# Softmax weights scaled on GpSimd before the products with the values, transposed two steps behind their scores, instead of scaling the attention output

### Which function is being tuned?

```python
def _mha(s, t, kv_w, q_w, o_w, o_b, mask):      # self attention: s = t = tn
    kv = s @ kv_w
    k, v = jnp.split(kv, 2, axis=-1)
    q = t @ q_w
    k, v, q = (_heads(k), _heads(v), _heads(q))
    scores = jnp.einsum('bhqd,bhkd->bhqk', q, k) * D ** (-0.5)
    scores = jnp.where(mask[:, None] == 0, jnp.float32(-1000000000.0), scores)
    attn = jax.nn.softmax(scores, axis=-1)
    o = jnp.einsum('bhqk,bhkd->bhqd', attn, v)
    o = o.transpose(0, 2, 1, 3).reshape(t.shape[0], t.shape[1], H * D)
    return o @ o_w + o_b

def step(t, p):                                 # one layer
    skv, sq, sow, sob, ckv, cq, cow, cob, w1, b1, w2, b2, pg, pb = p
    tn = _ln(t, norm_g, norm_b)
    t = _mha(tn, tn, skv, sq, sow, sob, tgt_mask) + t
    tn = _ln(t, norm_g, norm_b)
    t = _mha(src, tn, ckv, cq, cow, cob, src_mask) + t
    tn = _ln(t, pg, pb)
    t = t + (jax.nn.relu(tn @ w1 + b1) @ w2 + b2)
    return (t, None)
```

### What was edited?

The chain that spread the reciprocals over the output (`rx`, its transpose, `Rsb`) is taken out. Instead VectorE inverts two columns of sums each step (`invert`), and GpSimd multiplies the two 128x512 tiles of exponentials in place by their broadcast reciprocals; only the second tile of each layer's last step is scaled by VectorE. The transposes run two steps behind their scores rather than one, out of three buffers of `Ms` rather than two. `PV` is copied to `OT` unscaled, the projections come at another step, and the first slot of some later stages is moved by one.

```diff
--- before.py
+++ after.py
@@ -43,7 +43,7 @@
 
 
 
-PROJECTED = 2
+PROJECTED = 3
 
 AFTER = dict(T1=2, CS=3, CE=4, CN=4, CP=5, CO=5, T2=6, F1=7, FO=7, T0=8)
 NEARLY = dict(T1=5, CS=6, CE=8, CN=9, CP=9, CO=11, T2=13, F1=13, FO=14, T0=15)
@@ -51,9 +51,9 @@
 UNDER = dict(T1=5, CS=6, CE=8, CN=9, CP=10, CO=12, T2=15, F1=16, FO=17, T0=19)
 STAGES = (AFTER, NEARLY, MIDDLE, UNDER)
 SLOTS = (dict(T1=1, CS=0, CP=0, CO=1, T2=1, F1=0, F2=0, FO=1, T0=1),
-         dict(T1=0, CS=1, CP=2, CO=1, T2=0, F1=1, F2=1, FO=0, T0=1),
-         dict(T1=0, CS=0, CP=1, CO=0, T2=1, F1=1, FO=0, T0=0),
-         dict(T1=0, CS=0, CP=1, CO=0, T2=0, F1=0, FO=0, T0=1))
+         dict(T1=1, CS=1, CP=2, CO=1, T2=0, F1=1, F2=1, FO=0, T0=1),
+         dict(T1=1, CS=0, CP=1, CO=0, T2=1, F1=1, FO=0, T0=0),
+         dict(T1=1, CS=0, CP=1, CO=0, T2=0, F1=0, FO=0, T0=1))
 HALVED = 2
 CHAIN = ("T0", "T1", "T2", "CS", "CP", "CO", "F1", "F2", "FO", "KB")
 
@@ -107,7 +107,7 @@
 
 def projected_step(g, t):
 
-    return NP * (t + 1) + PROJECTED - (t == tiles_of(g) - 1)
+    return NP * (t + 1) + (PROJECTED if t < tiles_of(g) - 1 else 1)
 
 
 def prompt(g, s, fills):
@@ -285,13 +285,11 @@
         Ks = sb("Ks", [128, 2, 2, NP // 2, 128], F32R)
         Zs = sb("Zs", [128, NQ, 2, 2, 128], F32R)
         V = sb("V", [128, QT, H * HD])
-        Ms = sb("Ms", [128, 2, 2, S])
+        Ms = sb("Ms", [128, 3, 2, S])
         nmax = sb("nmax", [128, 2, 2])
-        rsum = sb("rsum", [128, 2, G, 2])
-        rinv = sb("rinv", [128, 2, G, 2])
-        rx = sb("rx", [128, 2, G, 2, HD])
+        rsum = sb("rsum", [128, 2, 2])
+        rinv = sb("rinv", [128, 2, 2])
         PT = sb("PT", [128, G + 1, 2, QT, 128])
-        Rsb = sb("Rsb", [128, 2, G, 128])
         OT = sb("OT", [128, 2, G, 128])
 
         kvm = sb("kvm", [128, 512])
@@ -362,7 +360,9 @@
         turned = [sem(f"turned{h}") for h in range(2)]
         pt_ready = [sem(f"pt_ready{h}") for h in range(2)]
         pv_done = sem("pv_done")
-        rinv_ready, rx_ready, r_turned, r_copied = sem("rinv_ready"), sem("rx_ready"), sem("r_turned"), sem("r_copied")
+        rinv_ready = sem("rinv_ready")
+        weighed = [sem(f"weighed{h}") for h in range(2)]
+        last_weighed = sem("last_weighed")
         ot_ready = sem("ot_ready")
         projected = sem("projected")
         x_max, x_sub, x_exp = sem("x_max"), sem("x_sub"), sem("x_exp")
@@ -412,6 +412,16 @@
 
         def rest_index(g, t):
             return g * QT + t
+
+        def wait_weighed(eng, m, h):
+
+            g, s = divmod(m, 4 * NP)
+            if h == 0:
+                eng.wait_ge(weighed[0], m + 1)
+            elif s == steps_of(g)[0] - 1:
+                eng.wait_ge(last_weighed, g + 1)
+            else:
+                eng.wait_ge(weighed[1], m + 1 - g)
 
         def all_steps(eng, entry, step):
             for g in range(NG):
@@ -584,16 +594,13 @@
                     add_bias(("T0", g, t), first_sb[:, g // NL, :])
 
             def step(g, s, n, own, fills):
-                if 1 <= s <= own and s % G == 0:
-
-                    k = n // G - 1
-                    pool.wait_ge(rinv_ready, k + 1)
-                    if k >= 2:
-                        pool.wait_ge(r_turned, k - 1)
-                    pool.sem_inc(pool_passed, 1)
-                    pool.tensor_copy(rx[:, k % 2, :, :, :].rearrange("p a h d -> p (a h) d"),
-                                     rinv[:, k % 2, :, :].rearrange("p a h -> p (a h)").unsqueeze(2)
-                                     .to_broadcast([128, 2 * G, HD])).then_inc(rx_ready, 1)
+                if 1 <= s <= own:
+                    m = n - 1
+                    pool.wait_ge(rinv_ready, m + 1)
+                    for h in range(2 if s < own else 1):
+                        pool.tensor_tensor(Ms[:, m % 3, h, :], Ms[:, m % 3, h, :],
+                                           rinv[:, m % 2, h:h + 1].to_broadcast([128, S]),
+                                           ALU.mult).then_inc(weighed[h], 1)
 
                 early, late = statistics_of(g, s)
                 for t in range(tiles_of(g) - 1):
@@ -833,21 +840,12 @@
                     for h in range(2):
 
                         dve.wait_ge(scored[h], n + 1)
-                        if n >= 2:
-                            dve.wait_ge(turned[h], n - 1)
+                        if n >= 3:
+                            dve.wait_ge(turned[h], n - 2)
                         dve.sem_inc(dve_passed, 1)
-                        dve.tensor_tensor_reduce(Ms[:, n % 2, h, :], SC[h][:, :], cap[:, s // NP, :], -SCALE,
+                        dve.tensor_tensor_reduce(Ms[:, n % 3, h, :], SC[h][:, :], cap[:, s // NP, :], -SCALE,
                                                  3.0e38, ALU.add, ALU.min,
                                                  nmax[:, n % 2, h:h + 1]).then_inc(capped[h], 1)
-                if 1 <= s <= own and s % G == 0:
-
-                    k = n // G - 1
-                    for h in range(2):
-                        dve.wait_ge(expd[h], n)
-                    if k >= 2:
-                        dve.wait_ge(rx_ready, k - 1)
-                    dve.sem_inc(dve_passed, 1)
-                    dve.reciprocal(rinv[:, k % 2, :, :], rsum[:, k % 2, :, :]).then_inc(rinv_ready, 1)
                 if 1 <= s <= own:
 
                     if s != own - 1:
@@ -863,13 +861,20 @@
                 for name in before:
                     if name not in waits:
                         normalise(name)
-                if 1 <= s <= own:
-                    m = n - 1
+                if s == own:
+                    copy_output(n)
+                if 2 <= s <= own + 1:
+                    m = n - 2
                     dve.wait_ge(turned[1], m + 1)
                     if m > G:
                         dve.wait_ge(pv_done, (m - G - 1) // G + 1)
                     dve.tensor_copy(PT[:, m % (G + 1), 1, :, :].rearrange("p a q -> p (a q)"), TR[1][:, :]).then_inc(pt_ready[1], 1)
                 if s == own - 1:
+                    invert(n)
+
+                    dve.wait_ge(rinv_ready, n + 1)
+                    dve.tensor_scalar(Ms[:, n % 3, 1, :], Ms[:, n % 3, 1, :], rinv[:, n % 2, 1:2], None,
+                                      ALU.mult).then_inc(last_weighed, 1)
                     for name in left(g, s - 1, fills):
                         take(name)
                 early, _ = statistics_of(g, s)
@@ -882,15 +887,12 @@
                     take(name)
                 for name in early:
                     variance(name)
-                if 2 <= s <= own + 1 and (s - 1) % G == 0:
-                    k = (n - 1) // G - 1
-                    dve.wait_ge(pv_done, k + 1)
-                    dve.wait_ge(r_copied, k + 1)
-                    if k >= 2:
-                        dve.wait_ge(projected, G * (k - 1))
-                    dve.sem_inc(dve_passed, 1)
-                    dve.tensor_tensor(OT[:, k % 2, :, :].rearrange("p a q -> p (a q)"), PV[:, 0:G * 128],
-                                      Rsb[:, k % 2, :, :].rearrange("p a q -> p (a q)"), ALU.mult).then_inc(ot_ready, 1)
+                if s < own - 1:
+                    invert(n)
+                if 4 <= s < own and s % G == 0:
+                    copy_output(n)
+                if s == own + 1:
+                    copy_output(n + 1)
                 if s >= own:
                     if s == projected_step(g, tiles_of(g) - 1):
                         add_projected(g, tiles_of(g) - 1)
@@ -900,6 +902,24 @@
                         normalise(name)
                     for name in fills[s - 1][2] + fills[s][1]:
                         take(name)
+
+            def invert(n):
+
+                for h in range(2):
+                    dve.wait_ge(expd[h], n + 1)
+                if n >= 2:
+                    for h in range(2):
+                        wait_weighed(dve, n - 2, h)
+                dve.sem_inc(dve_passed, 1)
+                dve.reciprocal(rinv[:, n % 2, :], rsum[:, n % 2, :]).then_inc(rinv_ready, 1)
+
+            def copy_output(n):
+
+                k = (n - 4) // G
+                dve.wait_ge(pv_done, k + 1)
+                if k >= 2:
+                    dve.wait_ge(projected, G * (k - 1))
+                dve.tensor_copy(OT[:, k % 2, :, :].rearrange("p a q -> p (a q)"), PV[:, 0:G * 128]).then_inc(ot_ready, 1)
 
             def rest(g, s):
 
@@ -1012,18 +1032,18 @@
 
             def exponentials(h, n):
                 act.wait_ge(capped[h], n + 1)
-                if n >= 2 * G:
-                    act.wait_ge(rinv_ready, n // G - 1)
-                act.activation(Ms[:, n % 2, h, :], Ms[:, n % 2, h, :], ACT.Exp, scale=-1.0,
+                if n >= 2:
+                    act.wait_ge(rinv_ready, n - 1)
+                act.activation(Ms[:, n % 3, h, :], Ms[:, n % 3, h, :], ACT.Exp, scale=-1.0,
                                bias=nmax[:, n % 2, h:h + 1],
```

(97 more changed lines are left out.)

### Where does the old version spend its time?

The page is one execution under the profiler, slowest core; times in us unless marked ns, Lnnn a source line. Parts: engine busy times, 40 slices in busy tenths (PEclk is TensorE's granted clock), DMA queues, the critical chain, the costliest instruction groups (busy, mean ns, idle before and its releaser), DMA issues. The chain is left out here.

```text
span 1915.9 us, 44913 instructions; the slowest of 8 cores (1906.3 to 1915.9 us)
## 1 busy us (share of the span) xinstructions
PE 1748.8 (91%) x14957; PEld 1454.6 (76%) x14957; DVE 1244.2 (65%) x3427; ACT 1183.9 (62%) x2958; POOL 318.0 (17%) x677
## 2 busy tenths in 40 slices
PE   5999899899999989989985999899899899989986
PEld 3787688688778868868863887788688688778865
DVE  3676667667667666766753776667667667666763
ACT  1766666576576666657632766666576576666653
POOL 1012112201201211220111012112102201211210
PEclk9999999999999999999986999999999999999997
DMA  6451361253246136226302451371352245137130
GB/s 168 109 152 32 78 170 50 65 140 98 65 97 154 29 81 169 51 69 147 86 8 66 117 132 39 82 185 33 79 148 67 67 112 137 35 82 187 35 82 2
DMA packets 196656, 177.39 MB, mean 93 GB/s; under 512 B 43216, under 2 KB 187472, under 8 KB 194128
## 3 DMA queue, kind: packets, MB, share of 16 engines
q1 hardware_dynamic: 196432, 174.52, 36.5%
HBM read 54.85 MB, written 0.07 MB: 29 GB/s over the span
## 5 line engine op out<-in xcount | busy, mean ns | idle before, releaser
L1017 ACT ACTIVATE Ms<-Ms,nmax 128x512 f32<-128x512 f32 x720 | 514.4, 715 | 351.5 <-DVE nmax L839 349.5
L839 DVE CUSTOM_DVE_ANT_0 Ms<-SC,cap 128x512 f32<-128x512 f32 x720 | 467.4, 686 | 102.0 <-PE SC L1225 96.5
L1238 PE MATMUL TR<-ident,Ms 128*128 128x128 f32 x2880 | 374.0, 273 | 0.0
L1238 PEld LDWEIGHTS TR<-ident,Ms 128*128 128x128 f32 x2880 | 327.7, 141 | 45.3 <-issue 36.6
L1261 PE MATMUL PV<-PT,V 128*64 128x128 f32 x5760 | 354.2, 276 | 0.0
L1224 PE MATMUL SC<-KS,Z 128*128 128x512 f32 x720 | 323.6, 449 | 14.8 <-DVE KS L777 11.2
L1261 PEld LDWEIGHTS PV<-PT,V 128*64 128x64 f32 x5760 | 310.7, 137 | 30.2 <-issue 30.2
L871 DVE COPY PT<-TR 128x512 f32<-128x512 f32 x360 | 247.9, 689 | 73.0 <-PE TR L1238 71.8
L1225 PE MATMUL SC<-KS,Z 128*128 128x512 f32 x720 | 285.8, 397 | 0.0
L594 POOL COPY rx<-rinv 128x256 f32<-128x256 f32 x180 | 71.9, 399 | 882.2 <-DVE rinv L850 880.7
L1030 ACT ACTIVATE PT<-TR 128x512 f32<-128x512 f32 x360 | 208.6, 580 | 3.3 <-PE TR L1238 2.1
(11 more groups left out here) (152 smaller groups left out, 2273.2 us busy)
## 6 DMA issues: line engine op xcount, KB each, us to landing
Z<-Zs SPq DMA_DIRECT2D x720, 128.0 KB, 2.4
KS<-Ks SPq DMA_DIRECT2D x192, 128.0 KB, 2.6
cqo_sb<-cqo SPq DMA_DIRECT2D x12, 1024.0 KB, 8.0
wk_sb<-wk SPq DMA_DIRECT2D x12, 512.0 KB, 5.4
wv_sb<-wv SPq DMA_DIRECT2D x12, 512.0 KB, 7.7
ckv_sb<-ckv SPq DMA_DIRECT2D x12, 512.0 KB, 6.3
wq_sb<-wq SPq DMA_DIRECT2D x12, 512.0 KB, 3.7
wo_sb<-wo SPq DMA_DIRECT2D x12, 512.0 KB, 3.9
```

Source lines behind the costliest of these rows:

```text
L839: dve.tensor_tensor_reduce(Ms[:, n % 2, h, :], SC[h][:, :], cap[:, s // NP, :], -SCALE, 3.0e38, ALU.add, ALU.min, nmax[:, n % 2, h:h + 1]) ...
L1017: act.activation(Ms[:, n % 2, h, :], Ms[:, n % 2, h, :], ACT.Exp, scale=-1.0, bias=nmax[:, n % 2, h:h + 1], accum_out=rsum[:, n // G % 2, ...
L1238: mm = pe.transpose(TR[h][:, c * 128:c * 128 + 128], Ms[:, m % 2, h, c * 128:c * 128 + 128], ident[:, :])
```

### What were the times without the change?

| | |
|---|---|
| time, median of 2 runs | 1916.56 us (1916.41 to 1916.71) |
| profiled execution: its own time / span of its slowest core | 1918.34 us / 1915.9 us |
| spans of the 8 cores | 1906.3 to 1915.9 us |
| mean granted TensorE clock, by core | 0.970 to 0.978 of full speed |
| busy: TensorE matmul / weight load | 1748.8 us (91%) / 1454.6 us (76%) |
| busy: VectorE / ScalarE / GpSimd | 1244.2 (65%) / 1183.9 (62%) / 318.0 us (17%) |

### What was predicted before the run?

The prediction took TensorE to bound the kernel, so only work taken from its queue or waits added to it counted: 1916.6 - 56 (reciprocal transposes) + 12 (layers' ends) = 1872 us, range 1846 to 1914.

### Faster or slower?

Run time went up by 2.9%.

The changed kernel takes 1971.89 us (median of 9 executions, from 1969.65) against 1916.14 us, a ratio of 1.0294 with a 95% interval of 1.0282 to 1.0306: 55.8 us slower, where 44.6 us faster was forecast.

The account below looks back on a forecast made before the run.

Parts of the forecast that it names:

- 56 us saved on TensorE: Every second step: dropping two transposes of the spread reciprocals frees 0.31 us for each of 180 groups, 56 us in all.
- 12 us lost at the layers' ends: Each layer's end: reciprocal and product stand unhidden between last exponentials and their transposes; 1 us for each of 12 layers.
- TensorE sets the pace where the change acts.: Where the change acts: TensorE, busy 1748.8 of 1915.9 us, limits; VectorE and ScalarE are under two thirds busy each.
- In the steps it fits: Between exponentials and transposes two steps later: 5.2 us hold a small reciprocal and 2.1 us of GpSimd products, about 2 spare.
- The strongest way to the slower side: GpSimd's products hold normalisations, delaying TensorE 0.3 us in 360 steps: 108 us, about 1965 us; slower by over 2%: 0.10.

### Why was the prediction wrong?

The forecast was 1872 us, from 56 us saved on TensorE and 12 us lost at the layers' ends; 1971.9 us was measured.

**The main cause, which the prediction did not have, is that the products with the values moved one step later.** As the transposes run two steps behind, the change moves the products of a pair of steps out of the odd step and into the next even one. In most of a layer that changes little. At its start it does: in steps 3 and 5 ScalarE and VectorE build the last keys that the scores of steps 4 and 6 need. With the products in them, and the chain of the reciprocals gone, these steps lasted 4.77 and 4.79 us, without the products 4.81 and 4.61 us. The 2.1 us of products had been covered, wholly or nearly, by that wait; in steps 4 and 6 nothing covers them, so those grew from 3.55 and 4.30 to 5.81 and 5.75 us. Measured alone, with the products later but the transposes one step behind and no scaling, the kernel took 1925 us, against 1868.7 us with the products at their old place: 56 us, of which about 43 arose in the first eight steps of a layer and 10 in steps 8 to 30 (an estimate from the step lengths). That run also kept the other moves of the change, the projections above all, so the 56 us are the price of the later products together with these.

Two runs show this from the other side. With fills exchanged, so that pieces of the keys for steps 4 and 6 are projected ahead of pieces of the values, and all the change's work kept, the kernel took 1939.3 us instead of 1971.9 us. And with some 35 us of idle transposes given to TensorE in steps 1 and 3 it took only 5 us longer; some 10 us of that came from the clock, which no longer fell in steps 2 and 4, so the added work was covered by more than half, not wholly.

**"TensorE sets the pace where the change acts."** This is the step that failed. The prediction read it from 91% busy time over the whole span and took every place in TensorE's queue for equally dear. It asked what the change removes and adds, and not what it moves out of a stretch where another engine ends last. In step 3 of a layer of the changed kernel TensorE was busy for 2.48 of 4.60 us, ScalarE for 4.24 and VectorE for 3.86; in the kernel before it had been busy for 4.80 of 4.90 us there, but ScalarE, with 4.50 us, stood right behind it, so that less work for TensorE could gain next to nothing. The price of moving the products is a term that the sum did not have; it measured 56 us.

**56 us saved by leaving out the transposes of the reciprocals.** Right in kind, slightly too large: with that chain taken out and nothing else changed the kernel took 1868.7 us instead of 1916.5 us, 48 us less. The spacing of matmul starts, 0.31 us, overstates it, as part of the gap ahead of the products is there with or without the chain; in a pair of steps without stalls 0.21 us were gained, 38 us for 180 groups. The layers' ends gave back more than two groups each are worth (436.3 to 423.3 us over 11 layers), perhaps by the Rsb copy.

**"In the steps it fits", about 2 us to spare for GpSimd.** Right for the transposes: outside the layers' ends TensorE hardly waited for a product (17.1 us in 11 waits, one at the end of each of the first eleven layers). Without the products the changed kernel took 1964.8 us, 7 to 9 us less; since its clock was lower (0.962 against 0.973), their real price may be up to 30 us. The strongest way to the slower side that the forecast named, small normalisations held behind the products for 108 us, gave about 1965 us, near the measured time, but by luck: these 7 to 30 us leave little room for its mechanism. It does exist in small: the wait of TensorE for `xhat` grew from 50.6 to 76.4 us, and without the products it was 58.7 us.

**12 us lost at the layers' ends.** Too small. The last step and the tail took 460.7 us in 11 layers against 423.3 us with the chain out alone, 37 us more, and 24 us more than the 436.3 us before. Most of the 37 us do not need the products: without them the same stretch took 453.1 us, and with the transposes one step behind as well 425.6 us. One group of transposes, about 1 us, now stands there in each layer (11 us). Part of the rest may be the clock: TensorE was at half clock there for 56 us in the run without the products, for 36 us in the changed kernel. And the last product is late by more than its own duration, as GpSimd works in order. The end of one layer in the changed kernel:

```profile
841.98 0.17 DVE L914 RECIPROCAL rinv<-rsum 128x2 f32<-128x2 f32 x1 [0.47 <-ACT Ms L1037]
...
843.31 0.69 DVE L804 TENSOR_REDUCE xmax<-XB 128x16 f32<-128x512 f32 x1
...
844.07 1.05 POOL L621 TENSOR_TENSOR XB<-XB,xmax 128x512 f32<-128x512 f32 x1 [4.25 <-DVE xmax L804]
...
845.08 1.04 POOL L601 TENSOR_TENSOR Ms<-Ms,rinv 128x512 f32<-128x512 f32 x1
...
846.17 1.09 PE L1268 MATMUL TR<-ident,Ms 128*128 128x128 f32 x8 [1.56 <-POOL Ms L601]
```

The reciprocals are there at 842.15 us, but ahead of the product in GpSimd's queue stands a subtraction of the cross attention that waits for `xmax` until 844.0 us. The product starts at 845.08 us, and TensorE stands idle for 1.56 us.

**The sum as it was measured:** 1916.1 - 48 (the chain) + 56 (products with the values a step later) + 47 (transposes a step later, with the scaling and its waits) = 1971 us. How the 47 us divide is open: the run without the scaling (1964.8 us) puts 7 to 9 of them to it and some 40 to the later transposes, 27 of these at the layers' ends (453.1 against 425.6 us). But it ran at half clock for 42 us more than the changed kernel did, 15 of them in step 4 and 20 at the layers' ends, for which no run shows the reason. Put at the full clock, the scaling would have up to 30 us of the 47 (an estimate).

### What carries over to other kernels?

An engine that is busy for 91% of the span is not the limit in every step: before work is moved, by one step only, look at what ends last in the step that it leaves and in the one that it enters. Work in the shadow of another engine's chain is nearly free; moved out of it, it costs its full time, and the step left behind hardly gets shorter. When a lag is changed, the fills have to be placed anew: putting what the next scores need ahead of what is now needed later gave back some 31 of 56 us here.

### What did the runs show of the hardware that was not expected?

GpSimd's products slow an unrelated operation of VectorE. The normalisation `xhat` (128x128, both operands in SBUF memory) in the changed kernel, then in the changed kernel without these products, which leaves out the scaling:

```profile
L668 DVE TENSOR_SCALAR xhat<-t,mv,rstd x142: 315/468/1111, 27.1 to 1960.0; 128x128 f32<-128x128 f32 x142
```

```profile
L653 DVE TENSOR_SCALAR xhat<-t,mv,rstd x142: 315/344/485, 29.5 to 1951.5; 128x128 f32<-128x128 f32 x142
```

The three numbers behind x142 are the shortest, median and longest duration in ns. Over all eight cores of the changed kernel the 440 normalisations that overlap a product of GpSimd have a median of 943 ns, the 696 that overlap none 346 ns. One of the long ones:

```profile
769.93 1.04 POOL L601 TENSOR_TENSOR Ms<-Ms,rinv 128x512 f32<-128x512 f32 x1
...
769.98 1.07 DVE L668 TENSOR_SCALAR xhat<-t,mv,rstd 128x128 f32<-128x128 f32 x1
```

It starts 0.05 us into a product of GpSimd and ends 0.08 us after it, three times its usual length, while the mask step, which reads the scores from PSUM, keeps its length (changed kernel, then before):

```profile
L846 DVE CUSTOM_DVE_ANT_0 Ms<-SC,cap 128x512 f32<-128x512 f32 x720 | 469.7, 688 | 142.3 <-PE SC L1237 137.6 <-issue 0.7
```

```profile
L839 DVE CUSTOM_DVE_ANT_0 Ms<-SC,cap 128x512 f32<-128x512 f32 x720 | 467.4, 686 | 102.0 <-PE SC L1225 96.5 <-DVE t L808 3.9
```

Its mean is 688 against 686 ns. The Trainium skill, SBUF — State Buffer, section "Who interferes with whom", says that a tensor_scalar in a mode that uses both of VectorE's ports shares a port pair with GpSimd, and that whoever starts first holds it for the whole instruction; the trace agrees, with 1.07 us for the one that starts behind a product against 0.34 us alone.

TensorE's clock fell to the lower of its two levels (1.2 instead of 2.4 GHz) behind an idle stretch of 2.15 us in step 3 of a layer: in the stage behind it the granted clock was 0.61, and eight transposes took 1.51 instead of 1.04 us. It did not do so in every layer: over 11 layers, mean of the cores, the changed kernel was at the lower level for 14.0 us in step 4 and for 6.7 us in step 2, the kernel before for none in either. With two pieces of the keys projected ahead of a piece of the values, which brought that stretch down to 0.2 us a layer, step 4 had none. So a wait can cost more than its length. In the changed kernel without GpSimd's products the clock records show 148.5 us at the lower level against 106.7 us, though TensorE was idle for less time in it (219 against 245 us, mean of the cores).
